# Expert layers on densely sorted rows in 39 tile-expert pairs, and routing tables in bfloat16 with the tile innermost

### What is the reference?

```python
def _L0_ffn_ref(input_features, centroids, ln_g, ln_b, w1, b1, w2, b2):
    x = input_features.reshape(-1, D)                      # 4096 x 128
    eid = jnp.argmax(x @ centroids.T, axis=-1)             # E = 8
    alpha = jax.nn.sigmoid(jnp.sum(x * centroids[eid], axis=-1, keepdims=True))
    xn = (x - mu) * jax.lax.rsqrt(var + EPS)
    xln = xn * ln_g[eid] + ln_b[eid]
    onehot = jax.nn.one_hot(eid, E, dtype=x.dtype)
    for e in range(E):
        h = jax.nn.relu(xln @ w1[e] + b1[e])               # F = 512
        ffn = ffn + onehot[:, e:e + 1] * (h @ w2[e] + b2[e])
    out = x + alpha * ffn
x = x + 0.5 * _L0_ffn_ref(_layernorm(x, axis=-1), ...)
x = x + _L0_attn_ref(_layernorm(x, axis=-1), ...)          # 16 heads of 8, causal softmax
x = x + 0.5 * _L0_ffn_ref(_layernorm(x, axis=-1), ...)
```

### What was edited?

The rows are sorted densely, without filling up, so there are 32 tiles; a tile that holds rows of several experts is taken once for each, and 32 + 8 - 1 = 39 pairs of tile and expert are run. A row carries its expert's number, and a pair's result is added to the rows in place with alpha set to zero in rows of other experts. Each tile is gathered, transposed and scattered once; rows and transposed rows stay in SBUF, and a tile is scattered when no later pair can touch it. The first product has the weights as stationary operand and gives the hidden layer transposed, so that its transposes go; bias and relu are applied to it in two parts by ScalarE and two by VectorE. The expert's scale is multiplied into w1 once, and its bias is taken through w1 into b1 by 33 small products in the first routing. For every pair the SyncE queue copies the pair's w1 within SBUF to one of four buffers. In routing the tables have the tile as innermost index, all operands in bfloat16, against a table of numbers that ScalarE fills once. Sums for a second norm are taken for more tiles at once. Fills and masks for attention move from routing and from GpSimd to ScalarE and VectorE at the start of the first expert stage.

```diff
-SLOTS = (N + E * (P - 1)) // P
-TRASH = N
-ROW = D + 3
-ALPHA, SLOPE, SHIFT = D, D + 1, D + 2
+PAIRS = NT + E - 1
+ROW = D + 4
+ALPHA, SLOPE, SHIFT, EXPERT = D, D + 1, D + 2, D + 3
...
-            link(nc.vector.tensor_tensor(gt[:], cum[:, :, NT - 1:NT].to_broadcast([P, E, NT]),
-                                         sh.thr[:].rearrange("p (o t) -> p o t", o=1).to_broadcast([P, E, NT]),
-                                         ALU.is_gt))
-            link(nc.vector.tensor_reduce(ntiles[:], gt[:], axis=AX.X, op=ALU.add))
-            link(nc.vector.tensor_tensor_scan(upto[:], sh.ones8[:], ntiles[:], 0.0, ALU.mult, ALU.add))
-            link(nc.vector.tensor_tensor(base[:], upto[:], ntiles[:], ALU.subtract))
-            link(nc.vector.tensor_scalar(base[:], base[:], float(P), None, ALU.mult))
...
-            nc.vector.tensor_tensor(at_hi[:, :, 0, :], sh.row_slots[:].rearrange("p (o n) -> p o n", o=1)
-                                    .to_broadcast([P, NT, SLOTS]),
-                                    hi[:].rearrange("p (t o) -> p t o", o=1).to_broadcast([P, NT, SLOTS]),
-                                    ALU.is_equal).then_inc(hi_ready, 1)
+            if f == 0:
+                dve.wait_ge(number_ready, 1)
+            over_s = lambda x: x.rearrange("p (o t) -> p o t", o=1).to_broadcast([P, NT, NT])
+            nc.vector.tensor_tensor(at_hi[:, 0, :, :], sh.number[:, 0:NT, :], over_s(hi[:]), ALU.is_equal).then_inc(hi_ready, 1)
             dve.wait_ge(hi_ready, 1)
-            nc.vector.tensor_tensor(at_hi[:, :, 1, :], at_hi[:, :, 0, :],
-                                    sh.tile_id[:].rearrange("p (t o) -> p t o", o=1)
-                                    .to_broadcast([P, NT, SLOTS]), ALU.mult).then_inc(hi_ready, 1)
-            for c in range(NCHUNK):
-                nc.vector.tensor_tensor(at_lo[:, chunk(c), :], sh.row128[:].rearrange("p (o n) -> p o n", o=1)
-                                        .to_broadcast([P, CT, P]),
-                                        lo[:, chunk(c)].rearrange("p (t o) -> p t o", o=1)
-                                        .to_broadcast([P, CT, P]), ALU.is_equal).then_inc(lo_ready, 1)
-            link(nc.vector.tensor_tensor(ge[:], sh.slot_id[:], upto[:, 0:E - 1].rearrange("p (o e) -> p o e", o=1)
-                                         .to_broadcast([P, SLOTS, E - 1]), ALU.is_ge))
-            link(nc.vector.tensor_reduce(slot_e[:], ge[:], axis=AX.X, op=ALU.add))
-            link(nc.vector.tensor_copy(sh.slot_expert[:], slot_e[:]))
+            nc.vector.tensor_tensor(at_hi[:, 1, :, :], at_hi[:, 0, :, :], over_s(sh.tile_id[:]), ALU.mult).then_inc(hi_ready, 1)
+            for c in range(LO_PARTS):
+                at = slice(LT * c, LT * (c + 1))
+                nc.vector.tensor_tensor(at_lo[:, :, at], sh.number[:, :, at], lo[:, at].rearrange("p (o t) -> p o t", o=1)
+                                        .to_broadcast([P, P, LT]), ALU.is_equal).then_inc(lo_ready, 1)
+                if c == 0:
+                    dve.wait_ge(exp_ready, 1)
+                    nc.vector.tensor_scalar(ex[:], sh.exp_mx[:], 2.0, 2.0, ALU.mult, ALU.add).then_inc(ex_ready, 1)
+                else:
+                    dve.wait_ge(ex_ready, 1)
+                    nc.vector.reciprocal(sh.rows[:, :, ALPHA], ex[:]).then_inc(alpha_ready, 1)
+            ends = cum[:, 0:E - 1, NT - 1:NT].rearrange("p e o -> p o e").to_broadcast([P, PAIRS, E - 1])
+            link(nc.vector.scalar_tensor_tensor(out=past[:], in0=ends, scalar=float(N - 1), in1=sh.pair_start[:],
+                                                op0=ALU.min, op1=ALU.is_lt))
+            link(nc.vector.tensor_reduce(pair_e[:], past[:], axis=AX.X, op=ALU.add))
+            nc.vector.tensor_copy(sh.pair_expert[:], pair_e[:])
+            nc.vector.tensor_scalar(sh.pair_mark[:], pair_e[:], -float(E), None, ALU.add)
...
-            if f == 0:
-                nc.vector.tensor_copy(row[:], sh.gather_row[:])
-            else:
-                nc.vector.scalar_tensor_tensor(out=row[:], in0=tile_of, scalar=float(P), in1=part_of,
-                                               op0=ALU.mult, op1=ALU.add)
-            link(nc.vector.tensor_tensor(tr[:], sh.trash[:], tr[:], ALU.subtract))
-            link(nc.vector.tensor_tensor(sh.scatter_row[:], row[:], tr[:], ALU.add))
+            if f:
+                link(nc.vector.scalar_tensor_tensor(out=sh.scatter_row[:], in0=tile_of, scalar=float(P), in1=part_of,
+                                                    op0=ALU.mult, op1=ALU.add))
...
+            def second_power(c, end):
+                pool.wait_ge(rstd_ready, end)
+                norm_second(nc, link, sh, norm, second, both, range(CT * c, CT * end), scale_ready)
             first_power(0)
-            second_power(0)
+            second_power(0, 1)
             first_power(1)
             if f:
-                second_power(1)
+                second_power(1, 2)
             first_power(2)
             first_power(3)
-            for c in range(1 + f, NCHUNK):
-                second_power(c)
             if f == 0:
-                clears = [nc.gpsimd.memset(q_op[:], 0.0) for q_op in sh.q_op]
-                link(clears[-1])
+                second_power(1, 2)
+            second_power(2, 4)
+            pool.wait_ge(scale_ready, NCHUNK)
+            back_numbers(nc, link, sh, norm, second, std_y, std_xn, range(NT), back_ready)
...
+            if f == 0:
+                act.wait_ge(sh.const_ready, CONSTS)
+                nc.scalar.activation(sh.number[:], sh.row128[:].rearrange("p (q o) -> p q o", o=1).to_broadcast([P, P, NT]),
+                                     ACT.Copy).then_inc(number_ready, 1)
...
+            rows(0)
+            if f:
+                rows(1)
             act.wait_ge(score_ready, 1)
             nc.scalar.activation(sh.exp_mx[:], score[:], ACT.Exp, scale=-1.0).then_inc(exp_ready, 1)
             if f == 0:
-                fill_outputs(nc, act, serial(act, Steps(act_step)), sh, fills)
-            for c in range(NCHUNK - 1):
-                rows(c)
+                rows(1)
+                act.wait_ge(b1_ps, 1)
+                nc.scalar.activation(sh.b1T[:].rearrange("p c e -> p e c"), ps_b1[:, 0:E * FC]
+                                     .rearrange("p (e c) -> p e c", c=FC), ACT.Copy).then_inc(b1_ready, 1)
+                act.wait_ge(b1_ready, 1)
+            else:
+                rows(2)
             act.wait_ge(hi_ready, 1)
-            nc.scalar.activation(at_hi[:, :, 2, :], at_hi[:, :, 0, :], ACT.Copy, scale=sh.part_id[:]) \
+            nc.scalar.activation(at_hi[:, 2, :, :], at_hi[:, 0, :, :], ACT.Copy, scale=sh.part_id[:]) \
               .then_inc(hi_parts, 1)
-            rows(NCHUNK - 1)
+            if f == 0:
+                rows(2)
+            rows(3)
...
+            if f == 0:
+                pe.wait_ge(sh.inner_loads, 16 * INNER_LOADS)
+                nc.tensor.matmul(ps_b1[:, 0:E * FC], sh.b1rows[:], sh.ident[0:E * FC, 0:E * FC], start=True, stop=False)
+                for e in range(E):
+                    for c in range(FC):
+                        ins = nc.tensor.matmul(ps_b1[:, e * FC + c:e * FC + c + 1], sh.w1[:, e, c * P:(c + 1) * P],
+                                               sh.cgbT[:, 2 * E + e:2 * E + e + 1], start=False,
+                                               stop=(e == E - 1 and c == FC - 1))
+                ins.then_inc(b1_ps, 1)
             pe.wait_ge(hi_ready, 2)
             pe.wait_ge(hi_parts, 1)
             for t in range(NT):
-                if t % CT == 0:
-                    pe.wait_ge(lo_ready, t // CT + 1)
-                ins = nc.tensor.matmul(invp[:, 0:3 * SLOTS], at_lo[:, t, :],
-                                       at_hi[:, t, :, :].rearrange("p a s -> p (a s)"),
+                if t % LT == 0:
+                    pe.wait_ge(lo_ready, t // LT + 1)
+                ins = nc.tensor.matmul(invp[:, 0:2 * NT], at_lo[:, :, t],
+                                       at_hi[:, 1:3, :, t:t + 1].rearrange("p a s o -> p (a s o)"),
...
+            for i in range(NT):
+                if i >= NGATHER:
+                    pool.wait_ge(gathered[i % NGATHER], 16 * (i // NGATHER))
+                nc.gpsimd.indirect_dma_start(xg[:, slot_of(i), :], None, sh.row_dram,
                                              bass.IndirectOffsetOnAxis(ap=sh.gather_row[:, i:i + 1], axis=0)) \
+                  .then_inc(gathered[i % NGATHER], 16)
+            target = sh.scatter_row if f else sh.gather_row
+            for i in range(NT):
+                pool.wait_ge(out_ready, i + E)
+                nc.gpsimd.indirect_dma_start(result, bass.IndirectOffsetOnAxis(ap=target[:, i:i + 1], axis=0),
+                                             xg[:, slot_of(i), 0:D], None, bounds_check=N - 1, oob_is_err=False) \
+                  .then_inc(scattered, 16)
+            pool.wait_ge(scattered, 16 * NT)
...
+        @blk.sync
+        def _(sp):
```

(191 more changed lines are left out.)

239 lines of the change are left out of this document (49 added, 190 removed).

### What did one profiled run look like?

One profiled execution on the slowest core, in us unless ns is written; L12 is line 12 of the kernel. 1 busy time (PEld: TensorE's weight loads), 2 busy tenths in 40 slices (PEclk: granted clock), 3 DMA queues, 4 the chain that ended last, 5 costly groups with the idle time before them and its releaser, 6 DMA issues. The chain is left out here.

```text
span 787.5 us, 17773 instructions
## 1 busy us (share of the span) xinstructions
PE 669.5 (85%) x5671; PEld 360.1 (46%) x5672; DVE 596.4 (76%) x1301; ACT 479.4 (61%) x759; POOL 383.1 (49%) x623
## 2 busy tenths in 40 slices
PE   5139999638399999999999999999999792599997
PEld 3127777425134444344434444434443281377775
DVE  7846666446398999999999999999997047466664
ACT  3724444239405787877788777888778745344442
POOL 5977777647542323233222233222332228367775
PEclk9569999959757999999999999999999996599999
DMA  9711212134711001111011111111100001211121
GB/s 269 288 55 43 52 48 45 29 108 132 234 40 45 22 26 45 46 44 30 19 44 45 46 34 26 32 46 45 30 19 4 1 1 55 79 43 49 53 48 26
DMA packets 32194, 46.23 MB, mean 59 GB/s; under 512 B 8317, under 2 KB 19738, under 8 KB 31990
## 3 DMA queue, kind: packets, MB, share of 16 engines
q1 hardware_dynamic: 27126, 35.79, 14.6%
q0 software_dynamic: 4992, 9.44, 5.1%
HBM read 30.02 MB, written 16.10 MB: 59 GB/s over the span
## 5 line engine op out<-in xcount | busy, mean ns | idle before, releaser
L1198 DVE TENSOR_REDUCE block_max<-psum 128x4 f32<-128x512 f32 x576 | 360.1, 684 | 17.4 <-PE psum L1249 7.3
L1157 ACT ACTIVATE a_probs<-psum 128x1024 f32<-128x1024 f32 (+1 forms) x320 | 285.4, 940 | 51.6 <-PE psum L1279 46.7
L1114 POOL TENSOR_SCALAR_AFFINE_SELECT a_probs<-a_probs 128x512 f32<-128x512 f32 x128 | 80.1, 638 | 246.4 <-ACT a_probs L1157 246.3
L1249 PE MATMUL psum<-k_op,q_op 64*128 64x128 bf16 (+2 forms) x1280 | 179.3, 272 | 15.4 <-PEq L752 12.4
L1304 PE MATMUL psum<-a_probs,v_aug 128*32 128x512 f32 (+3 forms) x1536 | 155.6, 497 | 2.9 <-POOL a_probs L1114 1.2
L1249 PEld LDWEIGHTS psum<-k_op,q_op 64*128 64x128 bf16 x1280 | 80.8, 96 | 155.5 <-DVE block_max L1198 126.1
L1279 PE MATMUL psum<-q_op,k_op 64*128 64x512 bf16 (+3 forms) x768 | 131.2, 330 | 3.7 <-ACT a_probs L1157 2.3
L657 DVE TENSOR_TENSOR e_hid<-psum,b_bc 128x512 f32<-128x512 f32 x78 | 53.9, 691 | 66.2 <-PE psum L696 66.2
L604 POOL DMA_INDIRECT e_xg<-row_dram,gather_row x78 | 76.4, 979 | 34.4 <-issue 19.8
L642 ACT ACTIVATE e_hT<-psum 128x512 f32<-128x512 f32 x78 | 46.6, 597 | 69.9 <-PE psum L706 69.9
L726 PE MATMUL psum<-w_sb,e_hT 128*128 x624 | 85.8, 280 | 3.0 <-ACT e_hT L642 3.0
(11 more groups left out here) (167 smaller groups left out, 751.7 us busy)
## 6 DMA issues: line engine op xcount, KB each, us to landing
row_dram<-att_sb SPq DMA_DIRECT2D x8, 524.0 KB, 2.7
q_dram<-q_parts SPq DMA_DIRECT2D x8, 384.0 KB, 2.9
k_dram<-q_parts SPq DMA_DIRECT2D x8, 384.0 KB, 3.5
q_op<-q_dram SPq DMA_DIRECT2D x32, 96.0 KB
k_op<-k_dram SPq DMA_DIRECT2D x96, 32.0 KB
q_op<-q_dram SPq DMA_DIRECT2D x96, 32.0 KB
k_op<-k_dram SPq DMA_DIRECT2D x32, 96.0 KB
x_sb<-in_x SPq DMA_DIRECT2D x4, 512.0 KB, 6.2
```

Of the source, the lines that this page charges most:

```text
L1114: nc.gpsimd.affine_select(out=block, in_=block, compare_op=ALU.is_ge, fill=0.0, base=0, pattern=[[0, 2], [0, 2], [1, P]], channel_multipli ...
L1157: nc.scalar.activation(probs[u % 2][:, pair, :, cols], scores[pair].rearrange("p (h q) -> p h q", q=QW)[:, :, cols], ACT.Exp, scale=SCALE) ...
L1198: nc.vector.tensor_reduce(places(ring[i][1]), ring_bank[i % NBANK].rearrange("p (a q) -> p a q", q=P), axis=AX.X, op=ALU.max).then_inc(rin ...
L1249: ins = nc.tensor.matmul(bank[:, col:col + width * P], q_op[g][rows, h // 2, t * P:(t + 1) * P], k_op[g][rows, h // 2, j * P:(j + width) * ...
```

### How long did it take before?

| | |
|---|---|
| time, median of 3 runs | 788.32 us (786.07 to 788.86) |
| the profiled execution | 790.45 us; its span 787.5 us |
| TensorE (PE) busy | 669.5 us, 85% |
| VectorE (DVE) busy | 596.4 us, 76% |
| ScalarE (ACT) busy | 479.4 us, 61% |
| GpSimd (POOL) busy | 383.1 us, 49% |
| mean granted TensorE clock | 0.919 of full speed |

### Faster or slower?

Change in run time: -2.4%.

| | before | after |
|---|---|---|
| time, median of 4 runs | 788.29 us (786.07 to 788.86) | 769.14 us (768.03 to 769.61) |
| span of the profiled execution | 787.5 us | 766.0 us |
| TensorE (PE) busy | 669.5 us | 658.4 us |
| VectorE (DVE) busy | 596.4 us | 565.3 us |
| GpSimd (POOL) busy | 383.1 us | 328.1 us |

The ratio is 0.976 (95% interval 0.9739 to 0.9782). Where the 21.5 us of the span went is read from the two timelines. A "result" is the start of the last VectorE operation of a slot or pair.

What follows compares the result with a forecast made beforehand. The prediction took gapless TensorE to bound the expert stages, with GpSimd close behind. Its terms, -15 - 15 for the stages, -4 for second routing, +2 for first routing and start, gave -32 us: 757 us, range 745 to 774.

Steps and rivals of the forecast that it cites:

- close behind: Expert stages: GpSimd's 64 indirect transfers take 83 us where 78 took 101, against TensorE's 76 us plus start; the gain holds.
- The step of 1.95 us: Expert stages, TensorE after the change: two products of 0.92 us each and 0.11 for the row transpose, down from 2.33.
- The case for the other side: Expert stages: weight copies with the gathers hold each step above 2.45 us; with the slower start 795 us; slower 0.05.
- 15 us for each expert stage: Both expert stages: TensorE's step shorter by 0.38 us over 39 steps gains 15 us in each.
- the forecast of 0.38 us a step: Expert stages: TensorE's step falls from 2.33 to 1.95 us, over 39 steps.
- Second routing, 4 us: Second routing: 7 us off VectorE for cheaper tables, 4 us counted since the write of the rows ends soon after.
- First routing and start, net loss of 2 us: First routing and expert start: 5.98 us cast goes, but 33 small products precede the inverse and the fill moves; 2 us lost.
- The fill that the prediction put ahead of VectorE's first hidden half: First expert stage's start: GpSimd's fill of q_op, about 7 us, moves to VectorE; part of the net loss of 2 us.

### Why was the prediction right in its direction and range and wrong in its terms?

**The main cause.** The kernel became faster, 788.29 to 769.14 us, since the change loosened two limits of the expert stages at once. TensorE had a step of 2.33 us for each of 39 slots; GpSimd needed 2.60 us for the gather and the scatter of a slot (0.98 + 1.01 us and twice 0.30 us of issue), hidden only as long as the gathers made ahead lasted. Taking the four transposes from the kernel before alone gave a ratio of 0.9939, taking 11 of its 39 gathers a stage alone 0.9962, and both together 0.9756, about as much as the whole change (0.976). There the time from the first to the last result of a stage fell from 93.3 to 84.4 us; with the change it is 80.5 and 83.0. How the rest divides no run shows: the change's pairs are also written out where the kernel before has a loop, and its last two steps take 0.98 and 0.87 us where they took 2.33 each. The change drops the transposes and needs 64 indirect transfers a stage where 78 were made; what else it gains (4.5 us between the stages, 3.8 behind the first) about pays for its later starts (4.7, 2.8 and 1.6 us).

**The step that failed first: TensorE alone priced the stage before.** The prediction took TensorE's 2.33 us as the limit because it had hardly a gap, put GpSimd "close behind" at 101 us for 78 transfers, and asked of GpSimd only whether it would hold the stage after the change. So the 14 transfers less stood in it as room for the gain, not as half of its cause. But 101 us was already longer than 39 x 2.33 = 91, and the stage took 108.5 us from its first gather to the end. Without the transposes alone a stage fell by only some 3 us, from 93.3 to 90.3, where 15 were forecast, and TensorE waited for gathered rows. With the slots of the kernel before written out in place of a loop, its long steps only moved, from the ends of the loop passes to late waits for gathered rows, and the time fell by 0.3%. In the changed kernel TensorE does not set most steps either: with 0.44 us a pair put back the time rose from a ratio of 0.976 to 0.981, where 0.44 x 39 x 2 = 34 us would have been the price if TensorE had the chain.

**The step of 1.95 us: right for TensorE, wrong for the stage.** TensorE's pieces are 0.89 + 0.89 + 0.11 = 1.89 us, but the results came 2.06 us apart in the early pairs and some 2.29 in the later ones. The prediction priced ScalarE and GpSimd against TensorE, and not VectorE. There a pair is a chain, whose pieces overlap a little: VectorE's half of the hidden layer 0.61, mask of alpha 0.27, sum 0.28, a wait of 0.24 for it, the last operation 0.35, and then an idle stretch of 0.48 to 0.86 us, mostly the sequencer's read of the pair's expert number from SBUF, which stood behind a wait for that chain's own result. Reading the number three pairs ahead gave steps of 1.96 us and 756.89 us, a ratio of 0.9552. That this is also the forecast of 757 us is chance: there the stages gained 18 and 20 us, not 15, and the start still cost more than was forecast.

**The copies of weights: the fear was the wrong one.** The case for the other side had the 256 KB copies hold each step above 2.45 us. They came in time: among the waits from 68 to 146 us TensorE has none for them. They cost something else: where they met VectorE's register read, it took 0.55 us in the median, not 0.305. With copies for the first four pairs only, the read was 0.305 in the median throughout, the first stage's steps 2.06, and the ratio 0.962.

**15 us for each expert stage:** 12.8 and 10.2 us between the first and the last result. Of either, 2.8 us lie in the last two steps (0.98 and 0.87 us for 2.33 each), which the forecast of 0.38 us a step did not have.

**Second routing, 4 us: near, at 3.0 us.** The prediction took 7 us off VectorE for cheaper tables and counted 4 of them. VectorE's path from the maximum of each row's affinities to the end of the tables fell from 19.8 to 10.6 us, more than the 7; 3.5 us of it was a wait for GpSimd's norm, which the new order of VectorE's operations does not have. But the gather waits for the stored rows and the inverse too and came only 3.0 us earlier after the maximum, 20.4 us behind it, not 23.4. The 4.5 us won in the whole stretch between the stages holds 1.5 more from q/k/v and attention; from the load for q, k and v to the maximum the traces of all ten kernels lie between 492.2 and 496.0 us, with kernels of the old and of the new routing at either end, so these 1.5 us are not shown to come from the change. The low table took 2.44 us, not 4.62, close to the half that was taken. On this the Trainium skill, "VectorE: DVE Perf Modes", in "The perf-mode tier table (the rule you actually need)", gives 1224 ns for a tensor_tensor of 2048 bf16 elements in SBUF, some half of its float32 time, and in "What auto-detection actually checks" wants every tensor 16-bit with unit step for that rate. The trace agrees: 1.22 us for each half of the table once all three operands are bfloat16 with the tile innermost.

**First routing and start, net loss of 2 us: too little for the start.** The gather came 4.65 us later and the first result another 2.80; 3.78 us came back behind the last result, where GpSimd had built masks: 3.7 us lost. The later gather is due to the bias products: the term named them without a price. Their 64 passes of one column took 13.81 us, 0.22 us each, with weight loads busy for 13.73 of them, at a granted clock of 0.50 (1.2 GHz) from 26 to 41 us. With them left out the gather started at 42.56 us, not 52.61, and the ratio was 0.9561. The 2.80 us stay without them (14.28 us from the gather to the first result; 14.19 with them, 11.39 before). TensorE's first product begins 7.1 us behind the gather, after the transposes of three gathered tiles, where it began 4.5 us behind it; in the second stage it is 6.7 and 4.3, and the first result comes 1.58 us later, for which the prediction had no term. No run separates the causes of these two. The fill that the prediction put ahead of VectorE's first hidden half cost nothing there: VectorE had ended it at 60.6 us and then waited 1.19 us for TensorE.

**The range held by its width.** Where 32 us were forecast, 19 came: the stages gave 23 us, not 30, and the starts cost more than was forecast. Nothing in the prediction's terms points to 769 us.

### What carries over to other kernels?

An engine without gaps need not be the only limit: add up what each engine needs for the whole stage, transfers made ahead included, before a cut on one of them is priced, and cut two limits together where two lie close. Price every engine's step after the change as a chain, with its waits on itself and its register reads, and not only as a sum of busy times. Small products with one column cost a weight load each, so they belong off the path to the next stage.

### What did the runs show of the hardware?

- A sequencer's read of one number from SBUF to a register took 0.305 us on VectorE in a quiet stretch and 0.55 in the median (0.47 to 0.57) in a stretch where it met copies of 256 KB within SBUF, with 0.19 us of register arithmetic behind it. The Trainium skill, "DMA: Bandwidth & Descriptors", in "Latency and other measured facts", gives a floor of about 600 ns for a `tensor_load`. This case's trace, whose TENSOR_LOAD of one number from SBUF took 0.30 us, does not agree, and 0.30 us decides here.
- A float32 product with a moving operand of one column cost 0.43 us in two passes at the granted clock of 0.50 (1.2 GHz), and the clock stayed there for the whole 13.8 us although TensorE was busy without a gap.
- An indirect transfer of 128 rows kept GpSimd 0.98 to 0.99 us in the median and 0.94 at the least, and 0.30 us more to the next, in every kernel. By that 78 of them need some 101 us (an estimate: 78 x 1.29), whatever the other engines do.
